# Reordering four stages of a mixed conv, attention and expert kernel between one image and the next

## The edit

- TensorE: the two register loads of expert numbers in "tokens and gates" stand behind the value products, not behind the router, and the experts use them again instead of loading anew. Of the six early up steps the first three use banks 4, 5 and 3 and wait for no step before them (before, all six shared banks 4 and 5); one more stands ahead of the forms, one behind the ranks, one behind the third `gw` product.
- The expert stage of TensorE and ScalarE is moved from the head of the loop to its end, so that their loop turn lies between experts and attention. The scores of the first two row tiles are computed one down block earlier.
- ScalarE: two early steps, not three, stand ahead of the copies of the transposed gates; the first exponential of the attention stands ahead of the last two row copies; counting rounds 1 to 3 start one step later.
- VectorE: the router weights are split; the first part stands ahead of the low queries, the second ahead of the wait for the transposed gates. The wait for all of `gw` stands behind the loop turn. The flag is formed on VectorE and signalled ahead of the last two operations of the search.
- GpSimd: the flag is reduced behind all `h_lo` steps, with one operation fewer; three `h_lo` steps stand behind the square root of the gates.

```diff
-COUNTS_BEFORE = {6: 0, 8: 1, 11: 2, 14: 3}
-EARLY, SOON = HT, HT // 2
-AMID = {1: 5}
+COUNTS_BEFORE = {6: 0, 9: 1, 12: 2, 15: 3}
+EARLY = HT
+EARLY_BANKS = (4, 5, 3, 4, 5, 4)
...
-                if 2 <= p < early:
-                    pe.wait_ge(s.h_act, STEPS * f + p - 1)
+                if 3 <= p < early:
+                    pe.wait_ge(s.h_act, STEPS * f + (p - 2 if p < 5 else 4))
...
@@ TensorE, tokens_and_gates
-                if soon:
-                    of_first, of_second = expert_index(table_next, 0), expert_index(table_next, 1)
...
+                if soon:
+                    of_early = (expert_index(table_next, 0), expert_index(table_next, 1))
                 for half in range(2, 4):
...
                 if soon:
-                    for p in range(SOON):
-                        up_step(f - 1, p, of_first, EARLY)
+                    up_step(f - 1, 0, of_early[0], EARLY)
+                    up_step(f - 1, 1, of_early[0], EARLY)
+                    pe.wait_ge(s.vg_evac, 4 * (i + 1))
+                    up_step(f - 1, 2, of_early[0], EARLY)
...
@@ TensorE, experts and main program
-                    if b == BLOCKS - 1 and before_last is not None:
-                        before_last()
+                    if b == BLOCKS - 2 and before is not None:
+                        before()
...
-                pe.wait_ge(s.bad_ready, i + 1)
                 scores(i, 2)
...
-            tokens_and_gates(2, 1)
+            of_early = tokens_and_gates(2, 1)
+            experts_and_scores(2, of_early)
             with pe.Fori(2, LAST) as i:
-                experts_and_scores(i)
                 attention(i, i - 2, True)
                 outputs(i - 2, range(0, 2))
-                tokens_and_gates(i + 1, i, i - 2)
+                of_early = tokens_and_gates(i + 1, i, i - 2)
+                experts_and_scores(i + 1, of_early)
...
@@ ScalarE
+                if search_image is not None:
+                    act.wait_ge(s.v_lo_done, 4 * (search_image + 1))
+                    exps(search_image, 0)
                 copy_rows(f, BLOCKS - 2, follows)
                 copy_rows(f, BLOCKS - 1, follows)
...
@@ GpSimd
-                    if search_image is not None and p == STEPS - HT // 2 - 1:
-                        unsettled(search_image)
+                if search_image is not None:
+                    unsettled(search_image)
...
-                g.tensor_tensor(bad[:, :], one_tile[:, :], found[:, :], ALU.subtract)
+                g.tensor_tensor(doubt[:, :], bad[:, :], one_tile[:, :], ALU.mult)
                 pool.drain()
-                g.tensor_tensor(lack[:, :], need8[:, :], bad[:, :], ALU.mult)
-                pool.drain()
-                g.tensor_reduce(bad_any[:, :], lack[:, :], AX.C, ALU.max).then_inc(s.bad_reduced, 1)
+                g.tensor_reduce(bad_any[:, :], doubt[:, :], AX.C, ALU.max).then_inc(s.bad_reduced, 1)
...
@@ VectorE, tokens_and_gates
+                if f is not None:
+                    router_compare(f)
                 for half in range(2):
                     low_queries(half)
...
                 for half in range(2, 4):
                     low_queries(half)
+                if f is not None:
+                    router_weights(f)
                 for b in range(2):
                     dve.wait_ge(s.pt_hi, 2 * i + b + 1)
...
-                if f is not None:
-                    router_weights(f)
...
-                dve.wait_ge(s.gw_ready, TILES * (i + 1))
...
             def search(i):
 
+                dve.wait_ge(s.gw_ready, TILES * (i + 1))
...
+                v.scalar_tensor_tensor(bad[:, :], found[:, :], 0.5, need8[:, :], ALU.is_lt, ALU.mult).then_inc(s.bad_ready, 1)
                 settled(v.tensor_tensor(hot[:, :, :], hot[:, :, :], zz[:, :, 0:8], ALU.mult))
-                v.tensor_reduce(kth[:, :], hot[:, :, :], AX.X, ALU.add).then_inc(s.bad_ready, 1)
+                v.tensor_reduce(kth[:, :], hot[:, :, :], AX.X, ALU.add)
```

More of the change, by code:

```diff
@@ L68, in up_bank @@
 def up_bank(p, early):
-    return 4 + p % 2 if p < early else p % 4
+    return EARLY_BANKS[p] if p < early else p % 4
 C_ID, C_UP, C_GRP, C_HM, C_P4, C_LT, C_UT, C_IOTA = 0, 128, 640, 736, 740, 744, 760, 776
@@ L233, in build @@
         bad = sb("bad", [128, TILES])
+        doubt = sb("doubt", [128, TILES])
         one_tile = sb("one_tile", [128, TILES])
@@ L770, in tokens_and_gates @@
                     router(f)
-                if soon:
-                    of_first, of_second = expert_index(table_next, 0), expert_index(table_next, 1)
+                of_early = None
                 def queries(half):
@@ L817, in tokens_and_gates @@
                 if soon:
-                    for p in range(SOON, EARLY - len(AMID)):
-                        up_step(f - 1, p, of_second, EARLY)
+                    up_step(f - 1, 3, of_early[1], EARLY)
                 pe.wait_ge(s.pt_hi, 2 * (i + 1))
@@ L825, in tokens_and_gates @@
                 last.then_inc(s.forms_done, 1)
+                if f is not None:
+                    ranks(f, RANK_BANK)
+                if soon:
+                    up_step(f - 1, 4, of_early[1], EARLY)
                 for n in range(TILES):
@@ L828, in tokens_and_gates @@
                         pe.wait_ge(s.gw_ready, TILES * i + n - 1)
+                    if soon and n == 1:
+                        pe.wait_ge(s.h_act, STEPS * (f - 1) + 3)
                     for b in range(2):
@@ L834, in tokens_and_gates, with experts @@
                     last.then_inc(s.gw_done, 1)
[L835 to L842, removed]
+                    if soon and n == 2:
+                        up_step(f - 1, 5, of_early[1], EARLY)
+                return of_early
+            def experts(f, of, early, free, before=None, follows=False, x_blocks=blocks_x, beside=None, of_early=None):
+                index, index_next = of_early or (expert_index(of, 0), expert_index(of, 1))
                 if free is not None:
@@ L932, in gates_done, with experts_and_scores @@
                 pe.wait_ge(s.table_ready, i)
-            def experts_and_scores(i):
+            def experts_and_scores(i, of_early):
                 def first_scores():
@@ L938, in first_scores @@
                     scores(i, 1)
-                experts(i - 2, table_next, EARLY, lambda: gates_done(i), first_scores)
+                experts(i - 2, table_next, EARLY, lambda: gates_done(i), first_scores, of_early=of_early)
             tokens_and_gates(1, 0)
@@ L946, in _ @@
             attention(1, None, True)
-            tokens_and_gates(2, 1)
+            of_early = tokens_and_gates(2, 1)
+            experts_and_scores(2, of_early)
             with pe.Fori(2, LAST) as i:
-                experts_and_scores(i)
                 attention(i, i - 2, True)
                 outputs(i - 2, range(0, 2))
-                tokens_and_gates(i + 1, i, i - 2)
-            experts_and_scores(LAST)
+                of_early = tokens_and_gates(i + 1, i, i - 2)
+                experts_and_scores(i + 1, of_early)
             attention(LAST, LAST - 2, False)
@@ L1157, in tokens_and_gates @@
                     act.wait_ge(s.b1_ready, f)
-                    for p in range(SOON):
-                        expert_step(f - 1, p, EARLY)
+                    expert_step(f - 1, 0, EARLY)
+                    expert_step(f - 1, 1, EARLY)
                 for b in range(2):
@@ L1167, in tokens_and_gates @@
                 if soon:
-                    for p in range(SOON, EARLY - len(AMID)):
+                    for p in range(2, 5):
                         expert_step(f - 1, p, EARLY)
@@ L1175, in tokens_and_gates @@
                     nc.scalar.copy(gw[:, n, :], PS[:, b:b + 2, :].rearrange("p a n -> p (a n)")).then_inc(s.gw_ready, 1)
-                    if soon and n in AMID:
-                        expert_step(f - 1, AMID[n], EARLY)
+                    if soon and n == 2:
+                        expert_step(f - 1, 5, EARLY)
             def router_exp(f):
@@ L1244, in outputs, with exps @@
                     c.then_inc(s.out_copied, 1)
-            def attention(i, f, following):
[L1247 to L1253, removed]
+            def exps(i, n):
+                act.wait_ge(s.negm_ready, TILES * i + n + 1)
+                if n >= 2:
+                    act.wait_ge(s.wt_done, 2 * TILES * i + 2 * (n - 1))
+                b = 2 * (n % 2)
+                a(E[:, n % 2, :], PS[:, b:b + 2, :].rearrange("p a n -> p (a n)"), ACT.Exp, bias=negm[:, n:n + 1],
+                  scale=EXP_SCALE, accum_out=esum[:, n:n + 1]).then_inc(s.e_ready, 1)
+            def attention(i, f, following):
                 def high_weights(n):
@@ L1260, in high_weights @@
                         nc.scalar.copy(WT[:, n % 2, 0, 512 * b:512 * b + 512], bank(4 + b)).then_inc(s.wt_hi, 1)
-                act.wait_ge(s.v_lo_done, 4 * (i + 1))
-                exps(0)
-                exps(1)
+                if f is None:
```

(29 more changed lines are left out.)

## The computation

```python
q, k, v, g = jnp.split(x @ W_qkvg + b_qkvg, 4, axis=-1)
attn_scores = softmax(einsum("bnd,bmd->bnm", q, k) * scale)
gw = softmax(g @ W_gp)                                # 49 columns
gw = einsum("bng,bmg->bnm", gw, gw)
mask = keep_top_values(gw, 0.2)                       # 204 of 1024 in each row
w = attn_scores * mask
attn_out = einsum("bnm,bmd->bnd", w / (w.sum(-1) + 1e-8), v)
...
probs = softmax(t @ gate_w + gate_b)                  # four experts, the two best are kept
h = gelu(einsum("bsd,edh->ebsh", t, w1) + b1)         # 768 hidden units
y = einsum("ebsh,ehd->ebsd", h, w2) + b2
out = einsum("bse,ebsd->bsd", masked, y)
```

## Where the time went without the edit

| | before |
|---|---|
| median of 3 runs | 3454.2 us (3447.9 to 3461.27) |
| profiled execution | 3455.74 us, span 3453.9 us |
| mean granted TensorE clock | 0.877 |
| TensorE busy | 2582.5 us (75%) |
| VectorE busy | 2536.4 us (73%) |
| ScalarE busy | 1818.9 us (53%) |
| GpSimd busy | 1647.4 us (48%) |
| one image (x-transposes of two neighbouring images start at 1904.84 and 2098.95 us) | 194.1 us |

### Profiler output for the unedited kernel

The page is one execution under the profiler, slowest core; times in us unless marked ns, Lnnn a source line. Parts: engine busy times, 40 slices in busy tenths (PEclk is TensorE's granted clock), DMA queues, the critical chain, the costliest instruction groups (busy, mean ns, idle before and its releaser), DMA issues.

```text
span 3453.9 us, 69960 instructions
## 1 busy us (share of the span) xinstructions
PE 2582.5 (75%) x21920; PEld 2060.8 (60%) x21920; DVE 2536.4 (73%) x5798; ACT 1818.9 (53%) x3547; POOL 1647.4 (48%) x1570
## 2 busy tenths in 40 slices
PE   1543547778788787878688787878788787878786
PEld 1422335657566665757566576757576665757676
DVE  5558887778788787877878787878778777877513
ACT  5232526456374746556374745646374746556454
POOL 0010304636555473645456473646555563646562
PEclk9666778999899898989899898989899898989998
DMA  9102103232321413232231413232321413222243
GB/s 214 33 20 118 56 1 87 57 69 64 78 69 38 103 42 91 59 77 63 68 74 41 99 46 82 65 75 65 80 67 44 98 40 91 60 67 64 65 102 79
DMA packets 358250, 242.58 MB, mean 70 GB/s; under 512 B 276641, under 2 KB 329665, under 8 KB 356674
## 3 DMA queue, kind: packets, MB, share of 16 engines
q1 hardware_dynamic: 322496, 171.45, 21.1%
q0 software_dynamic: 24576, 58.75, 5.6%
q10 hardware_dynamic: 10754, 7.00, 0.9%
HBM read 70.78 MB, written 103.42 MB: 50 GB/s over the span
## 4 chain that ended last, share of the span: by engine, by line
PE 29%; issue 25%; POOL 17%; DVE 16%; ACT 6%; DVEq 4%; POOLq 1%; ACTq 1%; DMA 1%; SPq 0%
POOL h_lo L1339 10%; POOL xs_dram L1362 6%; DVEq L1493 4%; PE PS L887 2%; PE PS L658 2%; PE PS L899 2%; PE PS L659 2%; PE PS L900 2%; PE PS L901 2%; PE PS L660 2%; PE PS L661 2%; PE PS L662 2%; DVE xn L1703 2%; DVE E L2031 2%; PE PS L698 1%
## 5 line engine op out<-in xcount | busy, mean ns | idle before, releaser
L1339 POOL TENSOR_TENSOR h_lo<-h,h_hi 128x512 f16<-128x512 f32 x495 | 630.9, 1284 | 436.4 <-ACT h_hi L1199 429.0
L1208 ACT ACTIVATE h<-PS,b_block 128x256 f32<-128x256 f32 x990 | 419.1, 483 | 288.4 <-PE PS L662 276.1
L697 PE MATMUL PS<-W2hl,h_hi 128*128 x2112 | 563.5, 267 | 0.0
L698 PE MATMUL PS<-W2hl,h_hi 128*128 x2112 | 562.4, 266 | 0.0
L699 PE MATMUL PS<-W2hl,h_lo 128*128 x2112 | 559.9, 265 | 0.0
L1931 DVE TENSOR_SCALAR_CACHE_REDUCE scr<-gw,PS 128x1024 f16<-128x1024 f32 x384 | 492.2, 1282 | 72.6 <-issue 37.3
L1260 ACT CAST WT<-PS 128x512 f16<-128x512 f32 x256 | 137.8, 588 | 445.5 <-PE PS L887 445.4
L899 PE MATMUL PS<-V,WT 128*128 128x192 f16 x1024 | 262.9, 257 | 88.7 <-issue 81.0
L1191 ACT ACTIVATE scr<-gw,nthr 128x1024 f16<-128x1024 f32 x256 | 295.0, 1152 | 63.2 <-DVE nthr L1905 39.0
L658 PE MATMUL PS<-X,W1hi 128*128 128x256 f16 x1056 | 289.6, 274 | 34.9 <-ACT h L1208 21.0
L1199 ACT CAST h_hi<-h 128x512 f16<-128x512 f32 x528 | 315.3, 640 | 0.0
(11 more groups left out here) (418 smaller groups left out, 7195.6 us busy)
## 6 DMA issues: line engine op xcount, KB each, us to landing
ys_dram<-y_rows SPq DMA_DIRECT2D x176, 192.0 KB, 2.0
res_dram<-t SPq DMA_DIRECT2D x15, 768.0 KB, 6.9
y<-res_dram SPq DMA_DIRECT2D x14, 768.0 KB, 9.0
x_main<-x SPq DMA_DIRECT2D x16, 512.0 KB, 3.8
out<-o_main SPq DMA_DIRECT2D x15, 512.0 KB, 2.9
gw<-x SPq DMA_DIRECT2D x8, 768.0 KB, 6.9
xs_dram<-rows SPq DMA_DIRECT2D x5, 1024.0 KB, 8.9
rem<-x SPq DMA_DIRECT2D x16, 256.0 KB, 4.2
```

The source lines that it names most:

```text
L697: mm(o, h_hi[:, b % 2, j // 2, tok], w_hi, start=False, stop=False)
L698: mm(o, h_hi[:, b % 2, j // 2, tok], w_lo, start=False, stop=False)
L1208: last = a(h32[:, p % 4, m], PS[:, up_bank(p, early), m], ACT.Gelu, bias=biases[:, b, j:j + 1], scale=1.0 / (S_X * S_W))
L1339: g.tensor_tensor(h_lo[:, b % 2, c, :], h32[:, p % 4, :], h_hi[:, b % 2, c, :], ALU.subtract).then_inc(s.h_lo_done, 1)
```

## Expected

Between one image's gates and the next one's experts, a chain of waits, not a busy engine, was taken as the bound. 5.5 + 3 - 2 = 6.5 us an image, over 14 images 91 us: 3454 - 91 = 3363 us, range 3315 to 3425.

## On the chip

Run time went down by 3.7%.

| | before | after |
|---|---|---|
| median | 3451.05 us (4 runs, 3445.58 to 3461.27) | 3323.86 us (4 runs, 3317.68 to 3330.03) |
| ratio to before | | 0.9628, 95% interval 0.9600 to 0.9655 |
| profiled execution | 3455.74 us, span 3453.9 | 3318.58 us, span 3316.6 |
| mean granted TensorE clock | 0.877 | 0.894 |

The account below looks back on a forecast made before the run.

Parts of the forecast that it names:

- The start of the search: Between one image's gates and the next one's experts: of about 9 us on VectorE, 5 to 6 reach counts and experts.
- the cost of the loop turn: TensorE's and ScalarE's loop turn now lies ahead of the attention: a loss of about 2 us an image.
- the tail: Far end of the expert stage: of VectorE's 7.1 us an image waiting for the first exponential, 3 us come back.
- three waits: Ahead of the counts: router weights fill a 4.01 us wait, register loads give about 1 us, loop turn at most 3.2.
- hardly move: ScalarE's copies of `gw` keep nearly their old time, so only part of VectorE's about 9 us comes through.
- The register loads: TensorE's 2.97 us of loads clear the queries' way but return behind the value products: only about 1 us counted.
- GpSimd's stop: At the far end GpSimd no longer stops its low halves to wait for the search; no size of its own.
- The way to the other side: Expert stage: later counts, later flag and two exposed 3.2 us turns lose 2 us an image, 3482 us; slower: 0.05.

## Afterwards

### Why the prediction was right, and where a term was mis-sized

The forecast was 3363 us in a range of 3315 to 3425, faster with a chance of 0.88. The kernel took 3323.86 us, ratio 0.9628: the direction and the range held, and the gain was 127 us where 91 were forecast. The start of the search and the cost of the loop turn came near their terms; the tail did not, and the result lies only 9 us inside the range's lower end.

**The main cause.** At the end of the expert stage the kernel before had one chain through four engines: VectorE's search, GpSimd's reduction of its flag, three low halves behind it, TensorE's last down block, ScalarE's row copy, table load and first exponential. The view of waits of the kernel before has its links apart: GpSimd for the search 177.8 us, VectorE for the exponential 85.2 us, and between them

```profile
ACT y_rows L1220 <- PE PS L699: 158.6, 32, 11.0
...
PE PS L692 <- POOL h_lo L1339: 147.1, 63, 12.2
```

From the end of the search to the first masked product it took 14.5 us; after the change 7.3. With both moves at that tail undone (flag ahead of the last low halves, exponential behind the row copies) the kernel took 3397.80 us, ratio 0.9855, which gives back 78 of the 128 us; with the flag alone 73. The second cause is the search's own start, 4.4 us earlier: with the router weights put back alone the kernel took 3388.26 us, 66 us given back. A third part is the head of the expert stage: with the loop turn of TensorE and ScalarE put back there the kernel took 3388.04 us, 60 us given back. The parts overlap. Five moves undone together (the flag, the exponential, the router weights, TensorE's register loads, and VectorE's wait for `gw` ahead of its loop turn) gave back only 76 us, and 52 stayed. Why they overlap is argued and not shown: in the timelines each lengthens one of two nearly equal chains, and a part of what a single one costs is the granted clock in the attention (last section).

**The start of the search: forecast 5 to 6 us, measured 4.4.** The forecast read it from three waits: the router weights filling VectorE's wait for the transposed gates, the register loads out of the queries' way, and VectorE's loop turn inside the wait for `gw`. All three are seen: the threshold came 4.4 us earlier and VectorE's first count too (40.2 to 35.7 us), with only 0.14 us between ScalarE's first count and VectorE's. The copies of `gw`, which "hardly move" in the forecast, ended 1.2 us later. Two things are seen ahead of them: three early steps and not two stand between them and the transposed gates, and TensorE waits 3.6 us (0.5 before) for the DMA of the rows of its first early step. The forecast does not have this wait: the queries came 3.0 us earlier, the DMA did not, and the copies of the transposed gates ended only 1.0 us earlier. TensorE's first down block started only 2.1 us earlier, but then took 3.3 us instead of 5.8, at a granted clock of 1.00 instead of 0.50, which the forecast does not have either.

**The register loads: forecast about 1 us, more than that.** With the loads put back behind the router the first query waits 3.00 us again, the experts start 2.1 us later, and the kernel took 3385.56 us, 60 us given back, of which a part is the clock in the attention. That they cost TensorE no idle time at their new place, behind the value products, was not foreseen.

**The tail: forecast 3 us, measured 7.2. This is the term that was mis-sized.** The forecast took VectorE's 7.1 us of waiting for ScalarE's exponential as the prize and expected 3 of them. It named GpSimd's stop (3.69 us in the timeline of before), but gave it no price, and did not follow it through the low halves into the last down block, for which ScalarE sat 8.29 us. The view of waits splits this chain over four rows; the timeline of its last 15 us shows it whole. The exponential moved alone is worth little: put back by itself, the kernel took 3348.28 us, 28 us given back.

**The loop turn ahead of the attention: forecast a loss of 2 us, measured 1.6** (11.6 us won at the first masked product, 10.0 at the first value product). What the same turn costs at its old place was missed: with the experts back at the loop's head the kernel took 3388.04 us, 60 us given back. TensorE's first down block then ends 5.5 us later, ScalarE's counts of the second to fourth round start 5.5 us later behind it, and the search ends 6.0 us later.

**The way to the other side** (counts a step later, flag behind all low halves and bare loop turns cost more than the head start) did not come about in the whole change. One piece of it is real: with the turned loop alone on the kernel before, the kernel took 3515.50 us, 1.7% slower, and an image lost 4.9 us, of which the bare turn ahead of the exponential, 2.33 us, is about half.

**The sum.** 4.4 + 7.2 - 1.6 = 10.0 us at the first value product and 10.4 for the image, where 5.5 + 3 - 2 = 6.5 were forecast. The last 0.4 us arise in the attention, where more images ran at the higher clock than before. The spans of the two profiled executions differ by 137 us, the medians by 127.

**What stays open.** The three banks of the early steps, the scores one block earlier, the counts one step later, the flag formed on VectorE and signalled earlier, the shorter reduction on GpSimd, and TensorE's wait for the flag ahead of the third scores, which the change drops, were never undone alone, so what of the gain is theirs is not known.

### What to carry to other kernels

Where an engine's in-order program holds a small step that waits for another engine's long search, look at what stands behind that step: here three low halves, 3.4 us together, stood behind a reduction that they did not need and held the last down block, and putting that reduction back ahead of them alone takes 73 of the 128 us away. Price a wait by following its chain through all engines to the next stage, not by the one row in which it shows. An earlier start can also end at a wait that was hidden before: here the queries came 3.0 us earlier, and 3.1 us more of waiting for a DMA took most of it. And parts of a reordering are not worth the same alone as together: the turned loop made the old kernel 1.7% slower, and its undoing makes the new one 60 us slower.

### What was not expected of the hardware

TensorE's granted clock differs between images of one execution that do the same work. The view of windows of the kernel after, for two images 183 us apart, from the last down block to the first value product, and from there to the last (columns: stretch, its length, busy us of PE, PEld, DVE, ACT and POOL with instructions, granted clock, DMA share, GB/s):

```profile
2500.10:2508.00 7.90, 5.30 (x28) 2.78 (x29) 5.28 (x9) 3.94 (x7) 3.46 (x5) 1.00 0.19 55
2508.00:2552.00 44.00, 37.24 (x315) 30.00 (x315) 39.14 (x79) 14.20 (x27) 31.22 (x34) 0.92 0.14 38
...
2683.20:2692.90 9.70, 7.00 (x30) 3.21 (x30) 5.41 (x9) 3.94 (x7) 5.02 (x6) 0.82 0.23 65
2692.90:2739.70 46.80, 39.14 (x315) 30.81 (x315) 40.43 (x79) 14.30 (x27) 30.88 (x33) 0.89 0.12 33
```

The two stretches take 51.9 us at 1.00 and 0.92, and 56.5 at 0.82 and 0.89. TensorE was idle for about the same time at the start of both (2.6 and 2.7 us; 2.4 to 2.8 over all 12 images). In that kernel 2 of 12 images entered the attention at 0.82; in the kernel before it was 5 of 12, at 0.83; with the register loads put back 11 of 12, and with the router weights put back 10 (one image more in each, the one with rows to search once more, stood still longer there and was lower). There the first value product comes 3.2 and 3.5 us later, but the last one 5.4. So a part of what a single undoing costs is this clock and not the wait that it restores, which is one reason why single undoings add up to more than the whole. What decides between the two levels no run here separates.

At the head of the expert stage the levels follow the idle time more closely. Windows of the kernel before, four us ahead of the first down block and the first four of it, and the same of the kernel after, where the block ends within the four:

```profile
2137.40:2141.40 4.00, 0.00 (x0) 0.00 (x0) 2.81 (x22) 1.33 (x2) 1.07 (x3) 0.87 0.04 8
2141.40:2145.40 4.00, 3.79 (x24) 3.56 (x25) 1.42 (x3) 3.90 (x7) 3.09 (x4) 0.50 0.25 87
```

```profile
2056.24:2060.24 4.00, 2.61 (x12) 0.72 (x10) 0.89 (x6) 3.57 (x5) 3.22 (x5) 1.00 0.16 57
2060.24:2064.24 4.00, 3.99 (x44) 3.58 (x45) 3.81 (x6) 3.90 (x7) 1.45 (x2) 1.00 0.22 78
```

Behind 4.63 us of idleness the granted clock is 0.50, which is 1.2 of 2.4 GHz, and the down block takes 5.8 us; behind 1.20 us it is 1.00, 2.4 GHz, and the same block takes 3.3. Between the two it is open again: with the router weights put back TensorE is idle 1.8 to 2.1 us there, and the block takes 4.9 to 5.1 us in 10 of 12 images and 3.3 in two.

The table load of ScalarE ahead of the first exponential takes 1.28 us in every image, before and after. The Trainium skill, page "ScalarE: Activation LUTs", section "What ACT_TABLE_LOAD costs", gives about 1283 ns for it, which the trace agrees with, and about 1380 ns of drain beside it; where the load followed a row copy (2031.34 + 0.48, load at 2031.84) the timeline shows 0.02 us between the two, so such a drain is not seen there.
